# First batch's gate split into halves, with the FFN started on its first half, in a one-core attention and expert-FFN block

### Which function is being tuned?

```python
def attention(x):                     # x: (4, 1024, 128), Wq Wk Wv: 128x128
    q, k, v = x @ Wq + bq, x @ Wk + bk, x @ Wv + bv
    s = causal(q @ k.T / 128 ** 0.5)
    e = exp(s - s.max(over=(-2, -1)))
    return (e / e.sum(over=(-2, -1))) @ v      # one maximum and one sum per batch

def ffn(x):                           # 8 experts of 176, shared 352
    scores = softmax(x @ gate_w.T)
    top2 = top_k(scores, 2); w = top2 / (top2.sum() + 1e-20)   # dense, zero elsewhere
    y = sum_e w[e] * ((silu(x @ wg[e]) * (x @ wu[e])) @ wd[e])
    return y + (silu(x @ swg) * (x @ swu)) @ swd

x = x + layernorm(attention(layernorm(x)))
x = x + layernorm(ffn(layernorm(x)))
```

### What was edited?

- The head computes the norm, gate logits, picks and expert weights of batch 0 for tokens 0 to 511 first (`gate_half(0)`), then starts FFN steps 0 to 4 on that half. The second half's norm, transposes, logits (`gate_half(1)`) follow among these steps; its picks, weights and transpose follow at steps 9, 11 and 12 of `body(1)`.
- The upper copy of the up weights (Wu_h) moves on ACT from between batch 0's exponentials to behind them; lower parts move on POOL.
- The down weights are centred on DVE in four parts ahead of x1's second half, and split on POOL in other parts: shared chunks, routed 0 to 4, routed 5 to 10, each with a semaphore count.
- The first three down steps (HEAD_DOWNS) move into the head; second keys and values of batch 1, and its key columns, move behind them. Fills go from 1, 2, 16, 3, 1 to 1, 3, 8.

```diff
-DOWN_CUT, DOWN_SLOT = 8, 7
-HEAD_STEPS, PROJECTED = 3, 4
+DOWN_CUT, DOWN_SLOT = 5, 7
+HEAD_STEPS, PROJECTED, HEAD_DOWNS = 3, 5, 3
@@ POOL
             pool.wait_ge(wu_upper, 1)
             lower_gate_up(Wu_l, Wu_s, Wu_h, parts(FF)[0:2])
-            pool.wait_ge(ez_ready, 1)
-            lower_gate_up(Wu_l, Wu_s, Wu_h, parts(FF)[2:5])
...
             pow_ln1(1, 0)
             pow_attention(0, 0)
+            lower_gate_up(Wu_l, Wu_s, Wu_h, parts(FF)[2:5])
+            pow_ln2(0, 0)
+            pow_attention(0, 1)
             lower_gate_up(Wu_l, Wu_s, Wu_h, parts(FF)[5:]).then_inc(wgu_split, 1)
             pow_ln1(1, 1)
-            pow_attention(0, 1)
-            pow_ln2(0, 0)
             pool.wait_ge(down_centred, 1)
-            split_down(0, 2)
+            split_down(NR, NC - 1)
+            pool.wait_ge(down_centred, 2)
+            split_down(NC - 1, NC, LASTC).then_inc(wd_split, 1)
             pow_ln2(0, 1)
-            split_down(2, DOWN_CUT)
-            pool.wait_ge(wn_ready, 1)
             pool.wait_ge(down_centred, 3)
-            split_down(DOWN_CUT, NC - 1)
-            split_down(NC - 1, NC, LASTC).then_inc(wd_split, 1)
+            split_down(0, DOWN_CUT).then_inc(wd_split, 1)
@@ POOL, body
+                    if first and k == HEAD_STEPS + LAG_H:
+                        pool.wait_ge(down_centred, 4)
+                        split_down(DOWN_CUT, NR).then_inc(wd_split, 1)
@@ PE
+            def gate_half(h):
+                pe.wait_ge(y2whole, h + 1)
+                if h == 1:
+                    pe.wait_ge(wT_ready, 1)
+                for t in range(h * TPH, (h + 1) * TPH):
+                    last = nc.tensor.matmul(DB[:, NE * t:NE * (t + 1)], second_norm_columns(0)[:, t * P:(t + 1) * P], gwT_s[:, :],
+                                            start=True, stop=True)
+                last.then_inc(gate_ps, 1)
@@ PE, body
+                        if first and k == PROJECTED:
+                            up_projection(f, k)
+                            keys(b, 1)
+                        elif last or k != at + 3 and (not first or k > PROJECTED):
                             projections(f, k)
-                        if k >= LAG_D and (last or k not in (at + 3, at + 4)):
+                        if first and k < LAG_D + HEAD_DOWNS:
+                            pass
+                        elif k >= LAG_D and (last or k not in (at + 3, at + 4)):
                             down(f, k - LAG_D, first)
...
-                    if k == 6 and not first:
+                    if k == 6:
                         values(b, 1)
...
+                    if k == at + 6 and first:
+                        weightsT(f, 1)
@@ PE, head
             fill(1, SC[1])
             max_all(0)
-            fill(2, SC[1])
+            fill(3, SC[1])
             sum_all(0)
             attend(0, 0)
             attend(0, 1)
             yT(1, 0)
-            fill(16)
-            keys(1, 0)
-            key_columns(0)
-            fill(3)
+            fill(8)
             y2T(0, 0)
-            values(1, 0)
-            y2T(0, 1)
-            fill(1)
-            gate(0, alone=True)
+            gate_half(0)
             pe.wait_ge(wgu_split, 2)
             projections(0, 0)
-            gate_projection(0, 1)
+            projections(0, 1)
+            pe.wait_ge(yf_ready, NH + 1)
+            keys(1, 0)
+            gate_projection(0, 2)
+            weightsT(0, 0)
+            up_projection(0, 2)
+            y2T(0, 1)
+            values(1, 0)
+            projections(0, 3)
+            gate_half(1)
+            projections(0, 4)
             yT(1, 1)
-            gate_projection(0, 2)
-            key_columns(1)
-            weightsT(0, 0, alone=True)
-            up_projection(0, 1)
-            up_projection(0, 2)
-            keys(1, 1)
-            projections(0, 3)
-            weightsT(0, 1, alone=True)
-            values(1, 1)
+            for k in range(HEAD_DOWNS):
+                down(0, k, True)
+                if k == 1:
+                    key_columns()
+                    gate_projection(0, PROJECTED)
             body(1, True)
@@ ACT, head
             for u in range(NU):
                 exps(0, u)
-                if u == 5:
-                    act.wait_ge(wu_loaded, 32)
-                    nc.scalar.activation(Wu_h[:, :], Wu_s[:, :], ACT.Copy).then_inc(wu_upper, 1)
             factor(0)
+            act.wait_ge(wu_loaded, 32)
+            nc.scalar.activation(Wu_h[:, :], Wu_s[:, :], ACT.Copy).then_inc(wu_upper, 1)
             o_squares(0, 0)
             ln1(1, 0)
+            x_squares(0, 0)
             o_squares(0, 1)
-            x_squares(0, 0)
-            yT(1, 0)
+            ln2(0, 0)
+            yT_upper(1, 0)
+            y2T_whole(0, 0)
+            y2T_upper(0, 0)
             x_squares(0, 1)
-            ln2(0, 0)
+            gate_half(0)
+            silu(0, 0, True)
+            yT_whole(1, 0)
+            silu(0, 1, True)
+            keys(1, 0)
             ln2(0, 1)
-            y2T_whole(0, 0)
+            silu(0, 2, True)
+            upper(0, 0, True)
             y2T_whole(0, 1)
-            y2T_upper(0, 0)
             y2T_upper(0, 1)
+            upper(0, 1, True)
             ln1(1, 1)
-            gate(0)
-            silu(0, 0, True)
+            silu(0, 3, True)
+            upper(0, 2, True)
             yT(1, 1)
-            silu(0, 1, True)
-            upper(0, 0, True)
-            silu(0, 2, True)
-            upper(0, 1, True)
+            gate_half(1)
             keys(1, 1)
             body(1, True)
@@ DVE, body
                     if k == HEAD_STEPS and first:
-                        values(b, 1)
+                        yT(b, 1)
+                    if k == HEAD_STEPS + 1 and first:
+                        key_column_terms()
+                    if k == HEAD_STEPS + 2 and first:
+                        keys(b, 1)
...
                     if k == at:
-                        if not first:
-                            values(b, 1)
+                        values(b, 1)
...
+                    if k == at + 3 and first:
+                        pick_experts(NH, tiles(1))
+                    if k == at + 5 and first:
+                        expert_weights(NH, tiles(1))
+                    if k == at + 6 and first:
+                        weightsT(f, 1)
@@ DVE, head
             sums(0)
+            ln1_variance(1, 0)
             scale_values(0, 1)
             epsilon(0)
-            ln1_variance(1, 0)
             ln1_variance(1, 1)
             x1(0, 0)
             centre_down(0)
+            centre_down(1)
+            centre_down(2)
+            centre_down(3)
             x1(0, 1)
             yT(1, 0)
-            centre_down(1)
-            keys_both(1, 0)
-            key_column_terms(0)
-            centre_down(2)
+            y2T(0, 0)
+            logits(0, tiles(0), 1)
+            dve.wait_ge(ramp_ready, 1)
+            pick_experts(1, tiles(0))
+            expert_weights(1, tiles(0))
+            weightsT(0, 0)
+            product(0, 0)
+            keys(1, 0)
+            product(0, 1)
             values(1, 0)
-            y2T(0, 0)
-            logits(0)
-            dve.wait_ge(ramp_ready, 1)
-            pick_experts(0)
-            expert_weights(0)
-            weightsT(0, 0)
             y2T(0, 1)
-            product(0, 0)
-            yT(1, 1)
-            key_column_terms(1)
-            product(0, 1)
             product(0, 2)
-            keys(1, 1)
-            weightsT(0, 1)
+            logits(0, tiles(1), NH)
             body(1, True)
```

More of the change, by code:

```diff
@@ L193, in y2_bank @@
         def y2_bank(b, h):
-            return [GB[2], UB[1]][h] if b == 0 else SC[h]
+            return [GB[2], SC[0]][h] if b == 0 else SC[h]
         def front_bank(b, h, what):
@@ L207, in gate_bank, with gate_passes @@
         def gate_bank(b, h):
-            return DB if b == 0 else SC[1 - h]
+            return DB if (b, h) == (0, 0) else SC[1 - h]
+        def gate_passes(b, h=NH - 1):
+            return h + 1 if b == 0 else NH + b
         def normalised_by_scalar(b, h):
@@ L373, in spread @@
                     if n == 0 and c == DOWN_SLOT:
-                        sp.wait_ge(wd_split, 1)
+                        sp.wait_ge(wd_split, 3)
                     if n > 0:
@@ L589, in yT @@
                 if h == 0 and b > 1:
-                    pe.wait_ge(lg_ready, b)
+                    pe.wait_ge(lg_ready, gate_passes(b - 1))
                 if h == 1 and b > 1:
@@ L595, in yT @@
                 if b == 1 and h == 1:
-                    pe.wait_ge(x1_ready, NH)
+                    pe.wait_ge(y2lo, NH)
                 if b == 0 and h == 1:
@@ L620, in values, with key_columns @@
                 last.then_inc(v_ps, 1)
[L622 to L627, removed]
+            def key_columns():
+                pe.wait_ge(v_ev, values_stored(1, 0))
+                pe.wait_ge(yhi, 2 * NH)
+                for t in range(NT):
```

(100 more changed lines are left out.)

9 lines of the change are left out of this document (3 added, 6 removed).

### What did one profiled run look like?

One profiled execution on the slowest core, in us unless ns is written; L12 is line 12 of the kernel. 1 busy time (PEld: TensorE's weight loads), 2 busy tenths in 40 slices (PEclk: granted clock), 3 DMA queues, 4 the chain that ended last, 5 costly groups with the idle time before them and its releaser, 6 DMA issues.

```text
span 380.2 us, 5917 instructions
## 1 busy us (share of the span) xinstructions
PE 360.0 (95%) x1844; PEld 290.5 (76%) x1844; DVE 258.0 (68%) x598; ACT 255.0 (67%) x649; POOL 213.8 (56%) x244
## 2 busy tenths in 40 slices
PE   7989889989999999989989999989999999999993
PEld 7879667759868787759867878868878877887882
DVE  5888777565876957646777885755747884584662
ACT  4664975665998656655998856656697856555652
POOL 4837837204986665304788665302668475666752
PEclk9998999999999999999999999999999999999999
DMA  7910008601300028411300008520220007651000
GB/s 197 282 58 3 1 2 236 177 32 58 89 23 0 28 54 246 121 29 33 108 28 20 10 29 238 143 64 28 73 69 2 28 29 216 184 193 50 18 9 28
DMA packets 27454, 30.74 MB, mean 81 GB/s; under 512 B 3128, under 2 KB 16160, under 8 KB 27424
## 3 DMA queue, kind: packets, MB, share of 16 engines
q1 hardware_dynamic: 26848, 30.24, 27.7%
q10 hardware_dynamic: 576, 0.13, 0.2%
HBM read 28.14 MB, written 2.23 MB: 80 GB/s over the span
## 4 chain that ended last, share of the span: by engine, by line
PE 68%; ACT 12%; DVE 11%; issue 4%; POOL 3%; DMA 1%; POOLq 0%; DVEq 0%; ACTq 0%
PE SC L685 9%; PE UB L327 5%; PE DB L765 5%; PE DB L766 5%; PE DB L771 5%; PE UB L328 5%; PE UB L329 5%; PE GB L327 5%; PE GB L329 5%; PE GB L328 5%; ACT OT L939 4%; PE SC L651 2%; ACT E L1010 2%; PE SC L585 2%; DVE nbias L1302 2%
## 5 line engine op out<-in xcount | busy, mean ns | idle before, releaser
L507 POOL TENSOR_TENSOR H_l<-work,H_h 128x512 fp32r<-128x512 f32 (+1 forms) x111 | 143.1, 1292 | 119.6 <-ACT H_h L1043 102.8
L1043 ACT ACTIVATE H_h<-work 128x512 fp32r<-128x512 f32 (+1 forms) x112 | 70.3, 627 | 18.2 <-DVE work L1435 15.7
L1422 DVE TENSOR_TENSOR work<-UB,WS 128x512 f32<-128x512 f32 x88 | 60.4, 686 | 31.9 <-PE UB L329 31.0
L1049 ACT ACTIVATE GB<-GB 128x512 f32<-128x512 f32 x88 | 51.4, 587 | 30.0 <-PE GB L329 29.4
L1435 DVE TENSOR_TENSOR work<-work,GB 128x512 f32<-128x512 f32 x88 | 60.4, 686 | 7.0 <-issue 4.3
L327 PE MATMUL UB<-Y_h,Wu_h 128*128 128x512 f32 (+1 forms) x112 | 44.9, 401 | 3.0 <-DVE work L1437 2.0
L327 PE MATMUL GB<-Y_h,Wg_h 128*128 128x512 f32 (+1 forms) x112 | 47.4, 423 | 0.0
L765 PE MATMUL DB<-H_h,Wd_h 128*128 128x512 f32 (+1 forms) x112 | 45.1, 403 | 0.3 <-ACT OF L1057 0.2
L329 PE MATMUL GB<-Y_h,Wg_l 128*128 128x512 f32 (+1 forms) x112 | 44.6, 398 | 0.0
L766 PE MATMUL DB<-H_h,Wd_l 128*128 128x512 f32 (+1 forms) x112 | 44.3, 396 | 0.0
L771 PE MATMUL DB<-H_l,Wd_h 128*128 128x512 f32 (+1 forms) x112 | 44.2, 395 | 0.0
(11 more groups left out here) (245 smaller groups left out, 674.8 us busy)
## 6 DMA issues: line engine op xcount, KB each, us to landing
WS<-wT_rows SPq DMA_DIRECT2D x32, 256.0 KB, 4.0
WS<-wT_rows SPq DMA_DIRECT2D x16, 224.0 KB, 3.8
WS<-wT_rows SPq DMA_DIRECT2D x16, 192.0 KB, 3.6
WS<-wT_rows SPq DMA_DIRECT2D x16, 160.0 KB, 3.9
WS<-wT_rows SPq DMA_DIRECT2D x16, 128.0 KB, 4.1
out<-X SPq DMA_DIRECT2D x7, 256.0 KB, 2.3
X<-in_L_attn_x SPq DMA_DIRECT2D x3, 512.0 KB, 5.1
WS<-wT_rows SPq DMA_DIRECT2D x16, 96.0 KB, 3.4
```

Source lines behind the costliest of these rows:

```text
L507: nc.gpsimd.tensor_tensor(H_l[0:r, q, :], H[0:r, q, :], H_h[0:r, q, :].bitcast(F32), ALU.subtract).then_inc(lo_ready, 1)
L1043: nc.scalar.activation(H_h[0:r, k % RING, :], H[0:r, k % RING, :], ACT.Copy).then_inc(hi_ready, 1)
L1049: nc.scalar.activation(GB[s % 3][:, :], GB[s % 3][:, :], ACT.Silu).then_inc(s_ready, 1)
L1422: v.tensor_tensor(TU[:, s % 2, :], UB[s % 2][:, :], WS[:, w, :], ALU.mult).then_inc(u_used, 1)
```

### What were the times without the change?

| | |
|---|---|
| median of 3 runs | 385.08 us (382.92 to 386.54) |
| the profiled execution | 381.97 us, span 380.2 us |
| busy, share of the span | PE 95%, DVE 68%, ACT 67%, POOL 56% |
| chain that ended last | PE 68%, ACT 12%, DVE 11%, issue 4%, POOL 3% |
| granted clock, mean | 0.994 |

### What was predicted before the run?

It took the head as bound by a chain through ACT, POOL and DVE, with ACT giving back the early start: plus 1.6, plus about half of 2 us, less 1, giving 386.6 us, 8 in 10 between 381.6 and 389.8.

### What happened to the run time?

The edit cost 2.0% of the run time.

| | before | after |
|---|---|---|
| median | 384.0 us (381.22 to 386.54, 4 runs) | 390.73 us (390.29 to 391.41, 4 runs) |
| ratio, 95% interval | | 1.0201 [1.0146, 1.0257] |
| profiled execution, its span | 381.97, 380.2 | 391.07, 389.3 |
| busy, share of the span: PE, DVE, ACT | 95%, 68%, 67% | 93%, 67%, 67% |
| mean granted clock | 0.994 | 0.975 |

The account below looks back on a forecast made before the run.

Parts of the forecast that it names:

- The FFN starts about 6.3 us earlier, near 43.0: Head, batch 0: with Y_l's first half ending near 43.0, the FFN's first projection, before at 49.30, begins 6.3 us earlier.
- The first half's picks take 4.4 us as before, and PE waits about 2 us for the product behind them: Head, DVE: 13 dependent steps of 0.23 us hardly shrink, 43.0 to 47.4; PE waits about 2 us.
- PE's own list ends near 60.7: PE's work from the FFN's start through batch 1's second keys ends near 60.7, PE alone some 3 us ahead of before.
- The chain keys, load, SiLU, product, lower keys: Ahead of batch 1's first scores: keys on ACT 61.4, lower keys 66.1, scores near 68.3, 1.6 us later than before.
- Half clock behind the idle time, 1 us and counted by half: PE idles some 4 us ahead of batch 1's first scores; half clock afterwards could cost another 1 us.
- The second half's picks, up to 1 us and counted by half: Steps 9 to 11, in batch 1's attention: 4 us of DVE work may add up to 1 us.
- Less 1 us for what the list overstates: Deduction of 1 us from the total, because the summed list of PE's work was taken to overstate.
- The up weights' copy gains almost nothing: On ACT, batch 0: the 1.67 us copy moves into idle ACT time and gains almost nothing.
- the strongest way to the other side: If the SiLUs keep pace and batch 1's scores start with PE's list, 3.5 us are gained: 381.5 us.

Follow-up runs that it names:

- both repairs: Changed kernel with SiLU and upper copy of steps 4, 5 ahead of second keys, gate exponential later, second half's picks at step 8, weights at 9: 381.29 us.
- SiLU first: Changed kernel with SiLU and upper copy of steps 4, 5 ahead of batch 1's second keys, second gate exponential behind batch 1's exponentials: 384.41 us.

### Why the prediction failed in its sizes though it named the mechanism

The change starts batch 0's FFN on the first 512 tokens and moves the second half's norm, gate and picks behind it. The prediction held that the early start would be given back by ACT ahead of batch 1's first scores, and forecast 386.6 us, 1.5 above the 385.08 it started from, most likely within 1%. Measured were 390.73 us against 384.0, ratio 1.0201 [1.0146, 1.0257]: slower, beyond the range's upper end of 389.8.

**The main cause** is the order of ACT's work around batch 1's second keys. SiLU of steps 4 to 6 stands behind the keys, with a table load of 1.28 us between them, since the gate's second exponential ahead of the keys had called for the other table. ACT is idle for 3.44 us ahead of the keys; then keys, load and SiLU of step 4 follow one another on ACT (62.19 to 64.77), and the product of step 4, weighting and product of step 5 and the lower keys on DVE (64.86 to 67.67), while PE idles for 4.17 us. Within that idle time, at 66.3, the granted clock falls to 0.50 and stays there through batch 1's second values and first scores, until 76.6. With SiLU and copy of steps 4 and 5 put ahead of the keys and the exponential behind batch 1's exponentials, and nothing else changed, the kernel took 384.41 us: 6.3 us were back, and 1.2 us remained over the kernel before as it ran beside it (383.17 us). Of the 6.3, moving the exponential alone gave 1.6 (389.11 us).

Step by step:

- **The FFN starts about 6.3 us earlier, near 43.0: right.** 42.80 instead of 49.33. But this was no gain of 6.5 us. Keys (0.71 us on PE), second transposes (0.44), values (0.81), the second half's logits (0.81) and half of the key columns (0.9 of 1.79), which used to stand ahead of the first projection, now stand behind it: 3.7 us of the 6.5 are an exchange of places.
- **The first half's picks take 4.4 us as before, and PE waits about 2 us for the product behind them: right in the first, wrong in the second.** 42.59 to 46.81 is 4.2 us (18 instructions, where the prediction counted 13). But PE did not wait for the picks: DVE, done with them, idled 1.95 us for PE's transpose of the weights, behind which the product stands. PE then waited 0.96 us for the product, and just as long with the head at clock 1.00.
- **PE's own list ends near 60.7: 1.5 us too early.** It ended at 62.17. The head ran at half clock from 42.4 to 45.9 (0.63 us a matmul instead of 0.39), which the sum did not hold, and the key columns took 1.79 us. With five more placeholder matmuls in PE's idle stretches of 0.74 and 0.69 us, in a kernel with both repairs, the clock stayed at 1.00 there and 1.6 us were gained (381.29 to 379.68).
- **The chain keys, load, SiLU, product, lower keys: right in its length.** It was put at 4.7 us from keys on ACT (61.4) to lower keys done (66.1); from 62.88 to 67.67 it took 4.8. It held four passes of ACT; of these one SiLU was waited for, and DVE's own work behind it took the rest of the time. First scores came at 70.59 and not 68.3, since the list was 1.5 us late and the values ran at half clock (2.08 us instead of 1.16).
- **Half clock behind the idle time, 1 us and counted by half: the term that was mis-sized most.** The step failed in treating as a chance what idle time of the length it forecast itself (4 us) brought in all three profiles of that order (idle for 4.17, 2.77 and 4.17 us, values at 2.08, 1.92 and 2.07 us). With placeholder matmuls in that idle time the stretch from first scores to attention sums took 18.1 us instead of 20.8, and the values 1.16 instead of 2.08: 3.6 us in all. The row that it went by, 3 us at clock 0.50 in the head before, was read as a price; but that fall came behind less idle time (0.96 us), and the clock stood at 0.50 for 3.4 us; here it stands there for 10.2 us, with 8 us of PE's work in it (67.7 to 76.6).
- **The second half's picks, up to 1 us and counted by half: mis-sized too.** They cost 2.7 us. With picks and weights moved to DVE's idle time ahead of the product of step 4, the kernel took 388.0 us, PE's wait of 1.93 us for the weights was gone and so was the half clock from 107.3 to 110.7. The waits are what costs, and not that half clock: in the kernel with SiLU and copy ahead of the keys the clock stayed at 1.00 behind the same wait, PE waited another 1.45 us for a product of DVE, and from step 10 to the first half's evacuation it took 22.0 us, against 21.7 in the changed kernel and 18.9 with the picks moved. The forecast counted DVE's busy time there (4 us), and not that PE's next projections stand behind the transpose that needs the last of the picks' results.
- **Less 1 us for what the list overstates: a deduction with no row behind it, and of the wrong sign.** The list ended 1.5 us late, not early.
- **The up weights' copy gains almost nothing: right.** The factors of batch 0's softmax start 0.08 us earlier (25.36 for 25.44). The attention sums of batch 0 ended no sooner: x's variance for batch 1 now stands ahead of the scaled values on DVE, PE idled 1.64 us at 29.5, and the half clock that stood there before (27.2 to 30.6) was gone; the two cancelled, and batch 1's first transposes started on PE at 36.98 instead of 36.80.

In the profiles the misses add up: 1.5 us for the list, 3.1 for the half clock (3.6 for 0.5), 2.2 for the picks (2.7 for 0.5) and 1.0 for the deduction, on top of the forecast 1.6, make 9.4 us, where the two profiled executions differ by 9.1.

Taken together, the two repairs gave 381.29 us, ratio 0.9948 [0.9915, 0.9982] to the kernel before, and with the head's clock kept 379.68 us, 0.9919 [0.9893, 0.9945]. So the changed order with its losses taken out is some 3 us ahead of before (0.81% of 384), near the 3.5 us that the prediction gave as the strongest way to the other side. Only about half of it is the early start: the kernel before took 380.93 to 381.8 us in its five runs with a mean granted clock of 0.998 (of 26 beside the experiments) and up to 385.11 in the others, and the repaired kernels 379.4 to 379.65 at 0.997 to 0.998. At the same clock that is 1.6 us; the rest goes with the clock. Against the last of these kernels the change loses 11 us: 6.3 by ACT's order, 3.1 by the late picks, 1.6 by the head's clock.

The Trainium skill, "TensorE: Matmul & The Clock Gate", section "Why this matters for your kernels", advises against long idle gaps between bursts of matmuls, since the clock goes back to its lower rate. The trace agrees here: within 4.17 us of idle time the granted clock fell to 0.50, which is 1.2 GHz, and 8 us of work ran at it.

### What carries over to other kernels?

When work is moved earlier on one engine, list for every other engine what stands ahead of the next thing that it must deliver: here two SiLUs that were ready to run stood behind keys that ACT had to wait for. Forecast idle time on TensorE ahead of a dense stretch can carry a second price, the half clock of the matmuls behind it: here it cost 3.6 us behind 4.17 us of idle time. Where the rows show such a fall behind idle time of that length, put the work that follows at half rate into the sum at full weight. A chain of small dependent steps for which the in-order tensor queue waits is priced by where its end falls, not by its busy time, and a different function on ScalarE between two uses of the same one costs two table loads (here at 57.23, in idle time, and at 62.90, on the chain).

### What did the runs show of the hardware that was not expected?

- The length of the idle time before it did not tell whether the clock fell. In the head PE was idle for 0.74, 0.69 and 0.25 us between 39.4 and 42.8. With the same instructions up to there, the clock fell to 0.50 between 41.8 and 43.4 in five profiles, for 3.4 us in four of them and for 6.8 us in the fifth, and stayed at 1.00 in a sixth. A wait of 1.64 us at 29.5 had clock 1.00 behind it; a wait of 1.93 us for the second half's weights had 0.50 behind it in the changed kernel and 1.00 in two others (exponential moved, and SiLU and copy moved as well). With the head's idle stretches filled the runs lay within 0.65 us (379.62 to 380.27), without that within 3.7 us (379.4 to 383.15). The spread goes with the clock: the ten runs without the filling took 379.4 to 379.65 us at a mean clock of 0.997 to 0.998, 380.31 and 380.73 at 0.993 and 0.989, 381.85 to 383.15 at 0.988 and less.
- A DVE instruction on four columns took 1.17 us instead of 0.16. It read two SBUF tiles (gsum and gtwo) and began at 105.40, behind a POOL subtraction that ran from 105.28 to 106.54, and ended with it at 106.57. In the kernel with SiLU first the same pair met at 97.79 and 97.90, again with 1.17 us; with the weights two steps earlier they didn't meet and it took 0.16. This is 1.0 of PE's wait of 1.93 us. The Trainium skill, "SBUF — State Buffer", section "SBUF: two separate sides", says that DVE and GpSimd share a pair of ports which the first comer holds for its whole instruction, and that a DVE operation with two SBUF inputs is among those that block, against a GpSimd operation that reads SBUF. The trace agrees: POOL's subtraction read SBUF too.
- A table load took 1.28 us, and SiLU started 0.01 us behind it (62.90, 64.19). The Trainium skill, "ScalarE: Activation LUTs", section "What ACT_TABLE_LOAD costs", has 1283 ns for the load, and adds a drain of 1380 ns to every switch. Here the load stood 0.02 us behind the keys (done at 62.88) and 0.01 us ahead of SiLU, so the load's length agrees and no such drain is seen in this place; the measurement decides.
